# Reordered pieces, scatters and zeroing, and a fourfold x0 in memory, in a graph kernel

**Profile.** The page is one execution under the profiler, slowest core; times in us unless marked ns, Lnnn a source line. Parts: engine busy times, 40 slices in busy tenths (PEclk is TensorE's granted clock), DMA queues, the critical chain, the costliest instruction groups (busy, mean ns, idle before and its releaser), DMA issues.

```text
span 3425.9 us, 56340 instructions
## 1 busy us (share of the span) xinstructions
PE 2890.2 (84%) x19845; PEld 1086.8 (32%) x19845; DVE 2843.0 (83%) x2310; ACT 1123.4 (33%) x2757; POOL 2477.9 (72%) x1866
## 2 busy tenths in 40 slices
PE   1699898898988989989889898888998988995664
PEld 0233232332333323233233232332333333332664
DVE  0688888898888888889888898888898988985877
ACT  1233232333233323333233332332333323321667
POOL 2577787787787778778777887877887877873222
PEclk9799999999999999999999999999999999998777
DMA  9978878888787887788877888777788887887997
GB/s 294 306 176 175 183 168 174 179 180 189 162 183 170 181 186 169 171 187 178 186 165 172 190 178 176 171 172 174 174 179 187 178 185 166 183 183 241 343 348 246
DMA packets 191151, 668.74 MB, mean 195 GB/s; under 512 B 32896, under 2 KB 96384, under 8 KB 140800
## 3 DMA queue, kind: packets, MB, share of 16 engines
q1 hardware_dynamic: 111136, 555.73, 68.7%
q0 software_dynamic: 47040, 48.21, 8.1%
q10 hardware_dynamic: 32928, 64.23, 5.0%
HBM read 523.53 MB, written 86.70 MB: 178 GB/s over the span
## 4 chain that ended last, share of the span: by engine, by line
POOL 31%; issue 25%; PE 22%; DMA 15%; ACTq 3%; ACT 2%; DVE 1%; POOLq 1%; SPq 0%; DVEq 0%
DMA acc<-UL,sidx 14%; POOL arena L455 9%; POOL arena L445 7%; PE banks L885 6%; PE banks L907 5%; PE banks L870 4%; ACTq L602 3%; PE banks L966 3%; POOL prior L464 2%; POOL front L393 2%; POOL front L391 2%; POOL arena L457 2%; POOL acc L436 2%; POOL front L405 1%; POOL SX L409 1%
## 5 line engine op out<-in xcount | busy, mean ns | idle before, releaser
L783 DVE TENSOR_TENSOR arena<-banks,RX 128x3072 f32<-128x3072 f32 x392 | 1312.4, 3348 | 30.5 <-PE banks L871 30.5
L774 DVE TENSOR_TENSOR arena<-banks,RX 128x1024 f32<-128x1024 f32 x588 | 716.9, 1219 | 456.1 <-PE banks L863 382.1
L885 PE MATMUL banks<-arena,weights 128*32 128x512 f32 x6272 | 771.8, 611 | 0.0
L907 PE MATMUL banks<-arena,sum 128*32 128x512 f32 x4704 | 746.3, 594 | 27.8 <-POOL arena L457 25.5
L760 DVE TENSOR_TENSOR arena<-banks,arena 128x1024 f32<-128x1024 f32 (+1 forms) x392 | 684.6, 1747 | 0.0
L436 POOL DMA_INDIRECT acc<-UL,sidx x196 | 316.8, 1616 | 430.9 <-DMA acc<-UL,sidx 203.4
L913 PE MATMUL banks<-arena,weights 128*32 128x512 f32 x1176 | 554.9, 594 | 0.0
L455 POOL TENSOR_TENSOR arena<-arena 128x1024 f32<-128x1024 f32 x196 | 521.6, 2661 | 17.0 <-DVE arena L774 16.8
L445 POOL TENSOR_TENSOR arena<-RX,arena 128x1024 f32<-128x1024 f32 x196 | 493.2, 2527 | 0.7
L457 POOL TENSOR_TENSOR arena<-arena 128x1024 f32<-128x1024 f32 x196 | 465.4, 2375 | 15.4
L870 PE MATMUL banks<-RX,weights 64*128 64x512 f32 x784 | 460.6, 669 | 5.2 <-DVE arena L783 5.1
(11 more groups left out here) (92 smaller groups left out, 3105.2 us busy)
## 6 DMA issues: line engine op xcount, KB each, us to landing
arena<-xs SPq DMA_DIRECT2D x784, 512.0 KB, 6.4
RX<-RX SPq DMA_DIRECT2D x294, 192.0 KB
acc<-zeros ACTq DMA_DIRECT2D x49, 640.0 KB
arena<-acc SPq DMA_DIRECT2D x49, 640.0 KB, 6.9
out_dram<-arena ACTq DMA_DIRECT2D x49, 640.0 KB, 6.7
rows<-srcT_dram SPq DMA_DIRECT2D x49, 256.0 KB, 5.8
arena<-xT_dram SPq DMA_DIRECT2D x18, 512.0 KB, 6.8
front<-xT_dram SPq DMA_DIRECT2D x15, 512.0 KB, 7.4
```

The costliest lines, as they stand in the source:

```text
L774: dve.tensor_tensor(out, p_banks[:, :, 0:T], by, ALU.mult).then_inc(p_made, 1)
L783: dve.tensor_tensor(ZZ[:, h, :, :].rearrange("p (n k) e -> p n k e", n=2), z_banks[:, :, 0:T].rearrange("p n (k e) -> p n k e", k=1) .to_b ...
L885: last = pe.matmul(acc0[32 * q:32 * q + 32, 0:T], W000[:, 4 * s + i, o:o + 32], PA[:, s % 4, i, :], start=(s == 0 and half == 0), stop=False)
L907: last = pe.matmul(acc1[32 * k:32 * k + 32, 0:T], sum4[:, 28 - 4 * s:60 - 4 * s], ZZ[:, s % 2, 3 * n + k, :], start=(s == 0 and n == 0), s ...
```

**Starting point.**

| | before |
|---|---|
| median of 3 (lowest to highest) | 3425.78 us (3421.69 to 3441.05) |
| profiled execution, its own time | 3427.72 us |
| its span | 3425.9 us |
| TensorE matmul busy | 84% |
| VectorE / GpSimd / ScalarE busy | 83% / 72% / 33% |
| share of the transfers' queue (q1), of 16 DMA engines | 68.7% |
| DMA share, 0 to 60, 60 to 120, 120 to 180, 180 to 240 us | 0.88, 1.04, 1.00, 0.84 |
| DMA share, 3000 to 3062 us (a late tile) | 0.81 |
| chain that ended last: GpSimd / issue / TensorE / DMA | 31% / 25% / 22% / 15% |

**Reference program.**

```python
xj0, xj1 = _split(node_features[col])
m0, m1 = _tp(xj0, xj1, e0, e1, wm000, wm011, wm101, wm110)
d0, d1 = _lin(xj0, xj1, lm0, lm1)
agg = jax.ops.segment_sum(_merge(m0 + d0, m1 + d1), row, num_segments=N)
a0, a1 = _split(agg)
x0, x1 = _split(node_features)
# _tp: out0 = (einsum('eu,ev,uvw->ew', x0, a0, wu000) + INV_SQRT3 * einsum('euk,evk,uvw->ew', x1, a1, wu110)) / sqrt(fan0)
#      out1 = (einsum('eu,evk,uvw->ewk', x0, a1, wu011) + einsum('euk,ev,uvw->ewk', x1, a0, wu101)) / sqrt(fan1)
u0, u1 = _tp(x0, x1, a0, a1, wu000, wu011, wu101, wu110)
ud0, ud1 = _lin(x0, x1, lu0, lu1)
return node_features + _merge(u0 + ud0, u1 + ud1)
# outside: layernorm(x + that)
```

**Patch.** Pieces move to new places in `AUX_AT`; at the start of a tile TensorE does the last contraction of the tile before and fills a bank before it waits for the pieces, and ScalarE takes the accumulators (`acc_out`) before the first piece. The shared steps are 1, 2, 3, 5 (were 0, 1, 3, 5). Scatters of a tile stand later in GpSimd's order, the fourth one at the start of the next tile. The marking of repeats (`repeats(.., 2)`) moves to the next tile on ScalarE. x0 is written four times, and 64 transfers to 16 partitions each replace 16 to 64. The 49 zeroings are issued by SyncE (10 before all, 6 before the first tile, the others spread over the first two) instead of ScalarE, and the first replications by ScalarE.

```diff
-SHARED = (0, 1, 3, 5)
+SHARED = (1, 2, 3, 5)
...
-AUX_AT = {(0, 0): "xt", (0, 2): "sx0", (0, 3): "ul0",
-          (1, 0): "ul1", (1, 1): "ud0", (1, 2): "sx1", (1, 3): "ud1",
-          (2, 0): "sx2", (2, 1): "ft0", (2, 2): "xr", (2, 3): "ft1", (2, 4): "ft2",
-          (3, 0): "a1", (3, 1): "ft3", (3, 2): "ft4", (3, 3): "a0"}
+AUX_AT = {(0, 0): "xt", (0, 1): "sx0", (0, 3): "ul0", (0, 4): "ul1",
+          (1, 0): "ud0", (1, 1): "sx1", (1, 3): "ud1", (1, 4): "sx2",
+          (2, 0): "ft0", (2, 1): "xr", (2, 3): "ft1", (2, 4): "ft2",
+          (3, 0): "a1", (3, 1): "ft3", (3, 3): "ft4", (3, 4): "a0"}
...
-        xs = nc.dram_tensor("xs", (2 * F0, T), f32, kind="Internal").ap()
+        xs = nc.dram_tensor("xs", (2 * 4 * F0, T), f32, kind="Internal").ap()
...
+                for r in range(4):
+                    u = F0 * (4 * (1 - par) + r)
+                    sp.dma_start(xs[u:u + F0, :], XT[64:128, 1 - par, :]).then_inc(xs_in, 16)
+
+            def copy_x0(t, s, par, halves=(0, 1)):
+
+                for h in halves:
+                    for r in range(4):
+                        u, p = F0 * (4 * par + r) + 8 * s + 4 * h, 64 * h + 16 * r
+                        sp.dma_start(PA[p:p + 16, s % 4, :, :].rearrange("p i e -> p (i e)"),
+                                     xs[u:u + 4, :].rearrange("(a i) e -> a (i e)", a=1).to_broadcast((16, 4 * T))
+                                     ).then_inc(pa_in[s % 4], 16)
+
+            def zero(n):
+
+                sp.dma_start(acc[n * TN:(n + 1) * TN, :].rearrange("(p a r) c -> p a (r c)", p=P, r=2),
+                             zeros[:, :, :].to_broadcast((P, JN // 2, 2 * C))).then_inc(acc_zeroed, 16)
...
                     elif front:
-                        copy_x0(t + 1, s - 4, 1 - par)
+                        copy_x0(t + 1, s - 4, 1 - par, (0,))
                         if s == 4:
-                            replicate(1, 1 - par, pos, "xr", x1_in)
+                            replicate(sp, 1, 1 - par, pos, "xr", x1_in)
                         elif s == 5:
-                            replicate(4, 1 - par, pos, "a1", a1_in)
+                            replicate(sp, 4, 1 - par, pos, "a1", a1_in)
+                        copy_x0(t + 1, s - 4, 1 - par, (1,))
+                    for n in range(zeroed[s], zeroed[s + 1]) if zeroed else ():
+                        zero(n)
...
+            for n in range(10):
+                zero(n)
             keep_x0(-1, 1, pro)
-            sp.wait_ge(xs_in, 16)
+            sp.wait_ge(xs_in, 64)
             for s in range(4):
                 copy_x0(0, s, 0)
-            replicate(1, 0, pro, "xr", x1_in)
-            replicate(4, 0, pro, "a1", a1_in)
-            body(0, 0, True)
...
+            for n in range(10, 16):
+                zero(n)
+            body(0, 0, True, range(16, 34, 2))
+            body(1, 1, True, (32, 35, 38, 41, 45, 49, 49, 49, 49))
...
                 first = isinstance(t, int) and t == 1
                 f, b, fresh = t + 1, t - 1, not back
                 gathers = front and not (isinstance(t, int) and t + 2 >= TILES)
+                if back and not first:
+                    scatter(t - 2, 3)
                 if front:
                     rest_x(f, 0)
                     rest_x(f, 1)
-                share(t, 0, par)
                 share(t, 1, par)
                 add_components(t, 0, fresh)
                 if front:
                     features(f, pos)
-                if back:
-                    scatter(b, 0, pos, first)
+                share(t, 2, par)
                 share(t, 3, par)
                 add_components(t, 1, fresh)
                 if gathers:
                     gather_start(t + 2, pos)
                     gather(0)
-                if back:
-                    scatter(b, 1, pos)
+                if back and not first:
+                    scatter(b, 0, pos)
                 if gathers:
                     gather(1)
                 share(t, 5, par)
                 add_components(t, 2, fresh)
                 if back:
-                    scatter(b, 2, pos)
+                    scatter(b, 0 if first else 1, pos, first)
                 if gathers:
                     gather(2)
                     gather(3)
                 if back:
-                    scatter(b, 3, pos)
+                    scatter(b, 1 if first else 2, pos)
                 mark_prior(t)
                 add_components(t, 3, fresh)
+                if first:
+                    scatter(b, 2, pos)
...
+                if back:
+                    repeats(t - 1, 2)
                 for m in range(S // 2):
                     for point in range(5):
+                        if back and (m, point) == (0, 1):
+                            acc_out(t - 1)
...
                     s = 2 * m
+                    u, v = (t, s - 1) if m else (t - 1, S - 1)
                     if m == 0 and back:
+                        contract_a(u, v)
+                        fill_p(t, 1, par, fresh)
                         pe.wait_ge(aux_evac, pos.before)
-                    fill_z(t, s, par, fresh)
+                        fill_z(t, s, par, fresh)
+                    else:
+                        fill_z(t, s, par, fresh)
+                        fill_p(t, 3 * m + 1, par, fresh)
                     pieces(m, 0)
-                    fill_p(t, 3 * m + 1, par, fresh)
-                    if m or back:
-                        u, v = (t, s - 1) if m else (t - 1, S - 1)
+                    if m:
                         contract_a(u, v)
                         sums(u, v)
-                        if m == 0:
-                            contract_b(u, S // 2 - 1)
+                    elif back:
+                        sums(u, v)
+                        contract_b(u, S // 2 - 1)
                     pieces(m, 1)
```

More of the change, by code:

```diff
@@ L252, in pa_landed @@
         def pa_landed(t, s):
-            return t * 64 + (32 * (s // 4) + 32)
+            return t * 256 + (128 * (s // 4) + 128)
         def a0_after(t):
@@ L260, in a0_after, with replicate @@
             return t * NAUX + (2 * NFRONT - 2 * NAUX + ORDER.index("a0") + 1)
+        def replicate(engine, first, other, pos, name, done):
+            engine.wait_ge(aux_evac, pos.after(name))
+            for w in range(1, 4):
+                engine.dma_start(RX[32 * w:32 * w + 32, other, first:first + 3, :], RX[0:32, other, first:first + 3, :]
+                                 ).then_inc(done, 16)
         block = ctx.enter_context(nc.Block())
@@ L286, in keep_x0, with body @@
                 sp.wait_ge(aux_evac, pos.after("xt"))
[L287 to L304, removed]
+                for r in range(4):
[11 more added lines that the diff above has]
+                             zeros[:, :, :].to_broadcast((P, JN // 2, 2 * C))).then_inc(acc_zeroed, 16)
+            def body(t, par, front, zeroed=None):
                 pos = body_pos(t, not (isinstance(t, int) and t == 0), front)
@@ L315, in body @@
                     elif front:
-                        copy_x0(t + 1, s - 4, 1 - par)
+                        copy_x0(t + 1, s - 4, 1 - par, (0,))
                         if s == 4:
-                            replicate(1, 1 - par, pos, "xr", x1_in)
+                            replicate(sp, 1, 1 - par, pos, "xr", x1_in)
                         elif s == 5:
-                            replicate(4, 1 - par, pos, "a1", a1_in)
+                            replicate(sp, 4, 1 - par, pos, "a1", a1_in)
+                        copy_x0(t + 1, s - 4, 1 - par, (1,))
+                    for n in range(zeroed[s], zeroed[s + 1]) if zeroed else ():
+                        zero(n)
             load_rows(0, first=True)
             pro = prologue_pos()
+            sp.wait_ge(zeros_made, 1)
+            for n in range(10):
+                zero(n)
             keep_x0(-1, 1, pro)
-            sp.wait_ge(xs_in, 16)
+            sp.wait_ge(xs_in, 64)
             for s in range(4):
                 copy_x0(0, s, 0)
-            replicate(1, 0, pro, "xr", x1_in)
-            replicate(4, 0, pro, "a1", a1_in)
-            body(0, 0, True)
-            with sp.Fori(0, (TILES - 3) // 2) as i:
-                body(2 * i + 1, 1, True)
-                body(2 * i + 2, 0, True)
+            for n in range(10, 16):
+                zero(n)
+            body(0, 0, True, range(16, 34, 2))
+            body(1, 1, True, (32, 35, 38, 41, 45, 49, 49, 49, 49))
+            body(2, 0, True)
+            with sp.Fori(0, (TILES - 5) // 2) as i:
+                body(2 * i + 3, 1, True)
+                body(2 * i + 4, 0, True)
             body(TILES - 2, 1, True)
@@ L427, in features, with scatter @@
                                    a4[:, :, 0:3, :].to_broadcast((P, J, 3, F1)), ALU.mult).then_inc(feat_pool, 1)
-            def scatter(b, j, pos, first=False):
-                pool.wait_ge(aux_evac, pos.after(f"ud{j // 2}"))
+            def scatter(b, j, pos=None, first=False):
+                if pos:
```

(31 more changed lines are left out.)

**Effect.** The edit cost 28.1% of the run time.

The kernel became much slower: 4394.89 us against 3433.41 us of the kernel before in the same comparison, a ratio of 1.281 (95% interval 1.276 to 1.286). The range of the prediction ended at 3440 us.

What follows compares the result with a forecast made beforehand. It took GpSimd, about 54 us of work plus scatter waits, to close the loop of about 60.8 us a tile. 3425.8 - 14 (waits) - 20 (start) gave about 3390 us; it predicted 3385, range 3290 to 3440.

Steps and rivals of the forecast that it cites:

- 0.4 MB more a tile: Four sources for x0, written each tile: 0.4 MB more, reads perhaps faster or not; counted as nothing.
- its rival towards a slower kernel: Late fourth scatter delays ScalarE's UL refill, spare bank stops TensorE: 1 us a tile more, 3445 us; slower overall 0.16.
- the sum of the orders: Whole kernel: 3425.8 us less 14 for GpSimd's loop waits and 20 at the start, about 3390 us.
- The 3.0 us a tile of waiting for UL: GpSimd's scatters in the loop: the wait for ScalarE's copy of UL, 3.0 us a tile, goes.
- The waits for landing: GpSimd's scatters in the loop: 3.7 us a tile stays, fourth scatter adds about 3; 6.7 of waits become 6.4.
- the 11.58 us between two scatters: Scatters with two pairs of gathers between: 11.58 us spacing, 4.89 idle, taken to persist between second and third.
- 20 were kept: Start: zeroing on SyncE brings pieces some 40 us earlier; zeroing returns in first two tiles, so 20 us gain.

**Why the prediction was wrong.**

**The main cause.** The change reads x0 back with transfers that each write 16 neighbouring partitions, where the kernel before wrote 64 (one half of the partitions). Each transfer reaches a quarter of its half, and each 8,192-byte packet takes 1008 ns instead of 627 at the median. A tile has 64 such packets an engine, so the engines are full for the whole tile (share 0.99 from 800 to 2800 us, 0.81 before) at 138 GB/s, and a tile takes 82.6 us instead of 61.7. With nothing altered but the partitions of each transfer (every fourth instead of 16 neighbours, with the same number, bytes, sources and orders) the kernel took 3204 us instead of 4395, and with every second 3175 us (one run each). The Trainium skill (SBUF — State Buffer, Door 1: The DMA port swizzle) gives 16 neighbouring partitions 4 ports and about 109 GB/s, 64 partitions 8 ports and about 218 GB/s. The queue that the copies are in moved 251.46 MB in 88.7% of 2000 us after (142 GB/s while busy) and 322.62 MB in 71.5% before (226 GB/s): the trace agrees in direction, but its step is smaller than the page's factor of two, and both rates are above the page's. With every fourth partition it was 365.37 MB in 70.1% of 2000 us, 261 GB/s.

**The step that failed.** The prediction priced the x0 part of the change (four writes of x0, 64 narrow reads a tile) as "0.4 MB more a tile" that may help or not, and counted nothing. By the run with the x0 part alone it costs 427 us, and put on top of the new orders 1087 us (4395 against 3307). It looked at the source side only and passed over the other half of the edit, the width of the destination; the DMA share of 0.81 in the loop left no room for packets 60% longer (0.81 x 1.6 is over 1). With the copies read by 64 rows again but from four places it was 3294 us, the same as with one place (3307 us), and with every fourth partition and one place it was 3183 us: the sources, which the prediction did weigh, don't matter. No side of its range had this cost in it, and its rival towards a slower kernel ended at 3445 us.

**The rival it named.** The prediction's strongest way to slower was the fourth scatter, which holds up UL (the results of the tile before) and so the spare bank: 1 us a tile, 3445 us. The new order does turn slow transfers into more waiting: with the x0 part alone in the old order the time was 3865 us (71.0 us a tile), together with the new order 4395 us (82.6 us), although the new order alone gains 4%. GpSimd's waits for the landing of a scatter are 8.9 us a tile in the first of these (249.9 us in 2000 us) and 20.6 in the second (499.3 us): the difference of 11.7 us is as large as that of the tiles, 11.6, which fits but doesn't prove that it is the same time. The chain that ended last has 2% of scatter landings in the first, where the replications hold it up (21%), and 41% in the second. In the second the third and fourth scatter each wait about 10 us for the one before, and the fourth stands ahead of the splitting of x for the next tile, whose pieces TensorE and then VectorE wait for (12.12 us in the tile at 2062 us). So a mechanism near the one it named was real, through the split of x rather than UL, but only because transfers had become slow. That packets themselves are longer in the new order (1008 ns against 888 ns in the old) isn't explained by any run; the new order also puts replications between the copies to the two halves, which was not undone alone.

**What the sum of the orders missed.** Without the x0 part the kernel took 3307 us (0.959 of before); the sum had said 3390 us. The 3.0 us a tile of waiting for UL did go. The waits for landing were mis-sized: expected about 6.4 us a tile, measured 2.6 (88.7 us in 34 tiles). The prediction took the 11.58 us between two scatters of the kernel before as what a landing needs wherever it stands; moved to another place in the tile, two scatters were 7.1 us apart with 0.44 us idle. Nor is a wait saved on GpSimd a gain in full: its waits at the scatters fell from 6.7 to 2.6 us a tile, the tile only from 61.7 to 59.5, as GpSimd then waited 2.2 us a tile for VectorE before one of its multiplies (74.7 us), where it had waited 16.8 us in the whole execution. The start gained 12.3 us where 20 were kept: GpSimd starts 58 us earlier, not 40, but the first scatter then waits 31.17 us for the zeroing. All of this is about 80 us (3390 against 3307), and the other way than the 1087 us of the x0 part.

**What stays open.** Why 64 small transfers to spread partitions (packets of 466 to 495 ns) beat 16 large ones to the same partitions (625 ns). The number of transfers and the copies are ruled out as costs, but how the engines divide between the two halves of the partitions wasn't tested; nor was a single transfer over all 128. Whether the full engines or the chain of scatter landings sets the 82.6 us wasn't separated either: a landing is itself longer when packets are, 15.6 us at the median from issue to landing from 800 to 2800 us.

**What to carry to other kernels.**

When a transfer is cut into narrower ones, look at which partitions each one writes: with 16 neighbours this kernel was 28% slower than before, with the 16 rows of each transfer spread over the half 7% faster. Where the same data goes to all partitions, the choice is free. And when the DMA share of a loop is 0.8, price a change of transfers by packet duration times packets before counting what an order of waits saves, since other transfers lengthen with it: the 640-byte packets of the queue that gathers and scatters are in took 94 ns at the median in the changed kernel and 74 ns before.

**What the runs showed of the hardware.**

- An 8,192-byte packet, from memory to SBUF, took 311 ns at the fast end (5th percentile) in the kernel before and 627 ns at its median; with 16 neighbouring partitions a transfer the median was 1008 ns. The number of packets was the same.
- 3,136 transfers of 128 KB cost no more than 784 of 512 KB if they are spread: the queue's share was 69.9% of 3202 us against 68.7% of 3426 us. SyncE issued 20 of them in 12.27 us in the loop of the change (from 2023.30 us).
- The landing of a scatter isn't fixed. Where the fourth scatter of a tile waited for the third, away from the ends, the two were 10.3 to 11.9 us apart in the kernel before, 17.1 to 19.2 in the changed one and 9.1 to 13.6 with the new orders alone. There 7.1 us sufficed between the second and third, at a DMA share of 1.04, so the share alone doesn't tell.
- Reading one copy of 8 KB with all engines was as fast as reading four (466 and 479 ns a packet at the median).
